# Graph network kernel, last stage: result stores moved from ScalarE's DMA queue into the queue of the loads, aggregate loaded one block later

## The chip, the cores and the metric

One core of a Trainium2 chip. The metric is the device time of one execution in microseconds (us), the median of several runs. The profile shown is of one such execution. SyncE (SP) and ScalarE (ACT) each have a DMA queue of their own here (q1 and q10 in the profile, SPq and ACTq in its rows); indirect transfers go through GpSimd's (q0). All of them are carried out by the core's 16 DMA engines.

## The reference

`x` has 100,000 rows (nodes) of 256 float32; `src`, `dst` are 25,000 edges, sorted by `dst`. Two graph layers follow each other, each with a residual and a row-wise layer norm:

```python
# layer 0: GIN convolution with batch norms over the 100,000 rows
agg = segment_sum(h[src], dst, N);  z = (1 + eps_gin) * h + agg
t = relu(batchnorm(z @ W1 + b1, g1, bt1))
out = relu(batchnorm(t @ W2 + b2 + h, g2, bt2))
x = layernorm(x + out)
# layer 1: sparse aggregation of a linear map
support = x @ W.T
out = segment_sum(edge_weight[:, None] * support[src], dst, N)
x = layernorm(x + out)
```

## The kernel before

The kernel is a row of stages with a barrier between them: a first segment sum into the table `agg`, a pass for the statistics of the first batch norm, a long pass with both dense layers that leaves the array `ubuf` (what the second batch norm is applied to), a message stage that adds weighted rows into the table `agg2`, and the last stage. Only the last stage is changed. It runs from about 4591 us of the span to its end.

The last stage goes over the rows in 98 blocks: `NE` is 97, blocks 0 to 96 have 128 partitions of `EG` = 8 rows of 256 values, 1 MiB in each array, and block 97 has `TE` = 84 partitions. For each block three arrays are loaded, each 1 MiB: `un` from `ubuf`, `xn` from `x`, `an` from `agg2`; the result is written from `an` to `out` (`out_dram` in the rows), 1 MiB again. Each of the three tiles has `EBUF` = 4 buffers, so block b uses buffer b mod 4. The trace names `agg2` as `agg`. The work on a block b, each engine in its own order:

- TensorE: `turn` (L1276) transposes `un` in two halves into `ut`; `back` (L1287) transposes the two halves back into `wr` after the relu. In a step the order is turn(b, 0), back(b-1, 1), turn(b, 1), back(b, 0).
- ScalarE: `relu` (L1311) applies the second batch norm and relu, channel by channel, on the transposed half; `scaled` (L1336) multiplies the centred `xn` by the inverse deviation; `deviation` (L1319, L1320); `result` (L1325) does the last scale and shift in `an` and counts `e_out`.
- VectorE: `add_x` (L1425) adds `wr` to `xn` half by half, `stats` (L1430) are the layer-norm statistics, `add_agg` (L1442) adds the scaled `xn` to `an` and counts `e_v` (2 a block), and short vector operations (L1394 to L1412) make the inverse deviations. In its step b VectorE does add_x(b), stats of block b, then add_agg and the second statistics of block b-2.

DMAs are ordered by the queue of their issuer and by semaphores. SyncE issues the loads. Its iteration b (before) is: wait until un of block b-4 is turned (`e_ut`), issue un[b] (L1259); wait until add_agg(b-4) is done (`e_v`), issue xn[b] (L1261); wait until the store of block b-6 has landed (`e_stored`), issue the aggregate an[b-2] (L1254). ScalarE issues the store of block b-4 in its step b, between the first relu and `scaled` (L1331); the wait there is for `e_out`, its own result. A wait in an engine's queue holds all that stands behind it in that queue.

Of the kernel before, what the change touches and what calls it, by code (L numbers as in the profile page):

```python
# [19 lines left out]
EBUF = 4  # L20
# [23 lines left out]
def over(eng, lo, hi, unroll, step):  # L44

    first = max(lo, 2 * unroll)
    n = (hi - first) // unroll  # L50
    if n < 2:
        first, n = hi, 0
    for b in range(lo, first):
        step(b, b % unroll, b // unroll)
    if n:
        with eng.Fori(0, n) as i:
            for s in range(unroll):
                b = first + s
                step(i * unroll + b, b % unroll, i + b // unroll)
    for b in range(first + n * unroll, hi):  # L60
        step(b, b % unroll, b // unroll)
# [13 lines left out]
def row_blocks(ap, sh, G=G):  # L75

    n = sh.N // (128 * G) * (128 * G)
    full = ap[0:n, :].rearrange("(b p g) d -> b p (g d)", p=128, g=G)
    tail = ap[n:sh.N, :].rearrange("(p g) d -> p (g d)", g=G)
    return full, tail  # L80


def block_of(views, b, P):
    full, tail = views
    return full[bass.ds(b, 1)].rearrange("a p d -> (a p) d") if P == 128 else tail


def gnn(nc, x, src, dst, ew, W1, b1, g1, bt1, W2, b2, g2, bt2, eps_gin, LW, out):
    sh = Shapes(x.shape[0], x.shape[1], W1.shape[1], src.shape[0])
    N, D, H, E, C, NG, NB, TP = sh.N, sh.D, sh.H, sh.E, sh.C, sh.NG, sh.NB, sh.TP  # L90
    KD, KH, NE, TE = sh.KD, sh.KH, sh.NE, sh.TE
# [7 lines left out]
    xve, agg2ve, uve, outve = (row_blocks(t, sh, EG) for t in (x, agg2, ubuf, out))  # L99
    whole = ExitStack()  # L100
    with whole:
        def sb(name, shape, dt, scope=whole):
            return scope.enter_context(nc.sbuf_tensor(name, shape, dt))
# [4 lines left out]
        def sem(name):  # L108
            return whole.enter_context(nc.semaphore(name))
# [118 lines left out]
        with ph, nc.Block() as block:  # L228
            @block.sync
            def _(sp):  # L230
                sp.wait_ge(consts_made, 1)

                def zero(z, slot, use):
                    sp.dma_start(agg_z[bass.ds(z, 1)].rearrange("a p r -> (a p) r"), zrows[:, :]).then_inc(table_zeroed, 16)

                over(sp, 0, sh.NZ, RING, zero)
                sp.wait_ge(table_zeroed, 16 * sh.NZ)
                for s in range(XRING):
                    sp.wait_ge(sums_ready, min(3 * s + 1, NG))
                    sp.dma_start(xb[s][:, :, :].rearrange("p g d -> p (g d)"), block_of(xv, s, 128)).then_inc(x_loaded[s], 16)  # L240
# [982 lines left out]
        an = [sb(f"an{s}", [128, EG, D], f32, ph) for s in range(EBUF)]  # L1223
# [7 lines left out]
        e_stored = [sem(f"e_stored{s}") for s in range(EBUF)]  # L1231
# [9 lines left out]
        e_out = sem("e_out")  # L1241

        def sweep(eng, step, lo=0):

            over(eng, lo, NE, EBUF, lambda b, s, u: step(b, s, u, 128))
            step(NE, NE % EBUF, NE // EBUF, TE)

        with ph, nc.Block() as block:
            @block.sync
            def _(sp):  # L1250
                def load_agg(b, s, u, P):
                    if not isinstance(b, int) or b >= EBUF:
                        sp.wait_ge(e_stored[s], u * 16)
                    sp.dma_start(an[s][0:P].rearrange("p g d -> p (g d)"), block_of(agg2ve, b, P)).then_inc(e_al[s], 16)  # L1254

                def load(b, s, u, P):
                    if not isinstance(b, int) or b >= EBUF:
                        sp.wait_ge(e_ut, b * 2 - 2 * EBUF + 2)
                        sp.dma_start(un[s][0:P].rearrange("p g d -> p (g d)"), block_of(uve, b, P)).then_inc(un_loaded[s], 16)  # L1259
                        sp.wait_ge(e_v, b * 2 - 2 * EBUF + 2)  # L1260
                        sp.dma_start(xn[s][0:P].rearrange("p g d -> p (g d)"), block_of(xve, b, P)).then_inc(xn_loaded[s], 16)  # L1261
                    load_agg(b - 2, (s - 2) % EBUF, u + (s - 2) // EBUF, 128)
                sweep(sp, load, 2)
                load_agg(NE - 1, (NE - 1) % EBUF, (NE - 1) // EBUF, 128)
                load_agg(NE, NE % EBUF, NE // EBUF, TE)

            @block.tensor
            def _(pe):
# [33 lines left out]
            @block.scalar  # L1302
            def _(act):
                def relu(b, half, P):

                    h2 = b * 2 + half
                    n = 4 * P
                    act.wait_ge(e_ut, h2 + 1)
                    after(act, e_wr, h2 - 1)
                    for h in range(KD):  # L1310
                        last = nc.scalar.activation(wt[half][:, h, 0:n], ut[half][:, h * 512:h * 512 + n], ACT.Relu,  # L1311
                                                    bias=cols2[:, KD + h:KD + h + 1], scale=cols2[:, h:h + 1])
                    last.then_inc(e_wt, 1)

                def deviation(b, j, s, P):

                    act.wait_ge(e_s[j], b + 1)
                    m2 = est[0:P, j, s % 2].rearrange("p q (e c) -> p (q e) c", c=3)[:, :, 2]
                    nc.scalar.activation(esd[0:P, j, s % 2, 1, :], m2, ACT.Identity, bias=epsc[0:P, :], scale=1.0 / D)  # L1319
                    nc.scalar.activation(esd[0:P, j, s % 2, 0, :], m2, ACT.Sqrt, bias=epsc[0:P, :], scale=1.0 / D).then_inc(e_sd[j], 1)  # L1320

                def result(b, s, P):
                    act.wait_ge(e_c[1], b * 5 + 5)
                    for g in range(EG):
                        last = nc.scalar.activation(an[s][0:P, g, :], an[s][0:P, g, :], ACT.Identity,  # L1325
                                                    bias=ers[0:P, 1, s % 2, 2, g:g + 1], scale=ers[0:P, 1, s % 2, 0, g:g + 1])
                    last.then_inc(e_out, 1)

                def store(b, s, P):
                    act.wait_ge(e_out, b + 1)  # L1330
                    act.dma_start(block_of(outve, b, P), an[s][0:P].rearrange("p g d -> p (g d)")).then_inc(e_stored[s], 16)  # L1331

                def scaled(b, s, P):
                    act.wait_ge(e_c[0], b * 4 + 4)
                    for g in range(EG):
                        last = nc.scalar.activation(xn[s][0:P, g, :], xn[s][0:P, g, :], ACT.Identity,  # L1336
                                                    scale=ers[0:P, 0, s % 2, 0, g:g + 1])
                    last.then_inc(e_x1, 1)

                def step(b, s, u, P=128, nextP=128):  # L1340
                    relu(b + 1, 0, nextP)
                    store(b - 4, s, 128)
                    scaled(b - 1, (s - 1) % EBUF, 128)
                    deviation(b, 0, s, P)
                    relu(b + 1, 1, nextP)
                    result(b - 3, (s - 3) % EBUF, 128)
                    deviation(b - 2, 1, s - 2, 128)
                relu(0, 0, 128)
                relu(0, 1, 128)
                for b in range(4):  # L1350
                    relu(b + 1, 0, 128)
                    if b >= 1:
                        scaled(b - 1, b - 1, 128)
                    deviation(b, 0, b, 128)
                    relu(b + 1, 1, 128)
                    if b >= 3:
                        result(b - 3, b - 3, 128)
                    if b >= 2:
                        deviation(b - 2, 1, b - 2, 128)
                over(act, 4, NE - 1, EBUF, step)  # L1360
                step(NE - 1, (NE - 1) % EBUF, None, 128, TE)
                store(NE - 4, (NE - 4) % EBUF, 128)
                scaled(NE - 1, (NE - 1) % EBUF, 128)
                deviation(NE, 0, NE, TE)
                result(NE - 3, (NE - 3) % EBUF, 128)
                deviation(NE - 2, 1, NE - 2, 128)
                scaled(NE, NE % EBUF, TE)
                store(NE - 3, (NE - 3) % EBUF, 128)
                result(NE - 2, (NE - 2) % EBUF, 128)
                deviation(NE - 1, 1, NE - 1, 128)  # L1370
                store(NE - 2, (NE - 2) % EBUF, 128)
                result(NE - 1, (NE - 1) % EBUF, 128)
                deviation(NE, 1, NE, TE)
                store(NE - 1, (NE - 1) % EBUF, 128)
                result(NE, NE % EBUF, TE)
                store(NE, NE % EBUF, TE)
                for s in range(EBUF):
                    act.wait_ge(e_stored[s], ((NE - s) // EBUF + 1) * 16)

            @block.vector  # L1380
            def _(dve):
# [110 lines left out]
```

## Time and profile before

| | |
|---|---|
| median of 3 runs | 5858.88 us (5853.59 to 5861.79) |
| the profiled execution | 5861.64 us |
| its span | 5859.9 us, so 1.7 us lie outside it |
| last stage, first issue to end of span | 4591 to 5860 us |
| mean granted TensorE clock over the span | 0.88 |

The span runs from the first to the last instruction. PE is TensorE, PEld its weight loads, DVE VectorE, ACT ScalarE, POOL GpSimd, SP SyncE. A name with q behind it (SPq, ACTq) is the engine's instruction queue, where DMAs are issued.

### The profile page before, as it was taken

The page shows a single profiled execution, that of the slowest core. Times are in us where ns is not written, and L with a number is a line of the kernel's source. Part 1 is how long each engine was busy: PE and PEld are TensorE (multiplying, and loading weights), DVE is VectorE, ACT ScalarE, POOL GpSimd, SP SyncE. Part 2 cuts the span into 40 slices and gives each one's busy share as a digit, 9 for nine tenths or more (in the row PEclk, how much of TensorE's full clock was granted, in tenths as well). Part 3 has the DMA queues.
Part 4 walks back from the last instruction along what each step waited for, and adds up shares of the span by engine and source line. Part 5 has one row for each costly group of instructions (what it writes and reads, how often), then busy time and mean ns, then how long its engine had stood idle before and what let it go on. Part 6 is the DMA issues. An engine that isn't in the chain of part 4 may idle for free. (4 is left out here: it accounts for less than half of the span.)

```text
span 5859.9 us, 89512 instructions
## 1 busy us (share of the span) xinstructions
PE 4257.9 (73%) x26732; PEld 3077.2 (53%) x26732; DVE 4077.3 (70%) x7028; ACT 3044.4 (52%) x5296; POOL 2511.9 (43%) x1483
## 2 busy tenths in 40 slices
PE   0266666688799999999999999977766444544443
PEld 0124444344467777777777777755555344444443
DVE  0264344699867777777777777766665578888877
ACT  0000000244356666666666666644443588888888
POOL 0007777200046666666666666668887100000000
PEclk9997777899999999999999999988898676666666
DMA  9705544799845555555555555545566599999997
GB/s 413 303 11 104 94 79 80 230 410 410 334 158 206 206 219 207 205 207 215 210 204 208 212 214 204 208 138 115 114 127 146 177 327 325 332 333 329 326 329 275
DMA packets 341962, 1309.89 MB, mean 224 GB/s; under 512 B 45705, under 2 KB 97668, under 8 KB 266828
## 3 DMA queue, kind: packets, MB, share of 16 engines
q1 hardware_dynamic: 211166, 973.80, 46.0%
q0 software_dynamic: 84672, 128.51, 12.1%
q10 hardware_dynamic: 46078, 207.03, 8.6%
q8 instruction: 21, 0.34, 0.0%
q14 instruction: 25, 0.20, 0.0%
HBM read 821.77 MB, written 487.39 MB: 223 GB/s over the span
## 5 line engine op out<-in xcount | busy, mean ns | idle before, releaser
L829 DVE TENSOR_TENSOR tl<-tf,th 128x512 f16<-128x512 f32 (+1 forms) x784 | 1058.8, 1407 | 262.4 <-ACT th L782 262.4
L900 POOL TENSOR_TENSOR usum<-usum,ub 128x1024 f32<-128x1024 f32 x196 | 643.8, 3284 | 667.8 <-DVE ub L842 667.7
L742 PE MATMUL pc<-w2h,th 128*128 128x256 f16 x3136 | 854.8, 273 | 1.4 <-DVE ub L842 1.4
L744 PE MATMUL pc<-w2h,tl 128*128 128x256 f16 x3136 | 854.8, 273 | 0.0
L743 PE MATMUL pc<-w2l,th 128*128 128x256 f16 x3136 | 854.8, 273 | 0.0
L1276 PE MATMUL ut<-ident,un 128*128 128x128 f32 x1568 | 334.2, 385 | 592.9 <-DMA un<-ubuf 552.2
L779 ACT ACTIVATE tf<-pt,bias,scale 128x512 f32<-128x512 f32 (+1 forms) x784 | 611.5, 780 | 9.6 <-PE pt L732 9.6
L782 ACT ACTIVATE th<-pt,bias,scale 128x512 f16<-128x512 f32 (+1 forms) x784 | 616.4, 786 | 0.0
L794 ACT ACTIVATE sq<-ub 128x1024 f32<-128x1024 f32 x196 | 207.2, 1057 | 782.2 <-DVE ub L842 782.2
L1276 PEld LDWEIGHTS ut<-ident,un 128*128 128x128 f32 x1568 | 287.9, 207 | 617.0 <-issue 433.2
L903 POOL TENSOR_TENSOR qsum<-qsum,sq 128x1024 f32<-128x1024 f32 x196 | 548.3, 2798 | 0.0
L263 ACT COPY sums<-comb 128x512 f32<-128x512 f32 x98 | 57.4, 586 | 800.9 <-PE comb L429 624.7
L732 PE MATMUL pt<-zh,w1h 128*128 128x512 f16 x1568 | 466.8, 379 | 5.4 <-issue 3.0
L732 PE MATMUL pt<-zl,w1h 128*128 128x512 f16 x1568 | 466.8, 379 | 0.0
L584 PE MATMUL pg<-zz 128*128 128x512 f16 (+1 forms) x1568 | 396.5, 352 | 96.5 <-DVE zz L508 96.5
L732 PE MATMUL pt<-zh,w1l 128*128 128x512 f16 x1568 | 466.5, 379 | 0.0
L1425 DVE TENSOR_TENSOR xn<-wr,xn 128x1024 f32<-128x1024 f32 x196 | 238.1, 1215 | 269.6 <-PE wr L1287 269.5
L1336 ACT ACTIVATE xn<-xn,ers 128x256 f32<-128x256 f32 (+1 forms) x784 | 323.6, 496 | 187.4 <-DVE ers L1407 187.3
L286 POOL DMA_INDIRECT rows_x<-in_x,picked x196 | 198.5, 1013 | 480.3 <-DVE picked L373 420.9
L1325 ACT ACTIVATE an<-an,ers 128x256 f32<-128x256 f32 (+1 forms) x784 | 396.2, 589 | 12.5 <-DVE ers L1412 6.7
L221 PE MATMUL keyrow<-diag,ones 128*128 128x256 f32 x392 | 196.7, 599 | 262.0 <-DVE diag L215 262.0
L429 PE MATMUL comb<-rows_x,sel 128*128 128x256 f32 x784 | 293.9, 540 | 122.3 <-DMA rows_x<-in_x,picked 122.1
(185 smaller groups left out, 9852.0 us busy)
## 6 DMA issues: line engine op xcount, KB each, us to landing
agg<-zrows SPq DMA_DIRECT2D x196, 1024.0 KB, 18.7
xb<-in_x SPq DMA_DIRECT2D x195, 512.0 KB, 9.5
ab<-agg SPq DMA_DIRECT2D x195, 512.0 KB, 8.8
xc<-in_x SPq DMA_DIRECT2D x195, 512.0 KB, 4.7
ac<-agg SPq DMA_DIRECT2D x195, 512.0 KB, 5.5
ubuf<-ub ACTq DMA_DIRECT2D x195, 512.0 KB, 4.7
un<-ubuf SPq DMA_DIRECT2D x97, 1024.0 KB, 11.6
xn<-in_x SPq DMA_DIRECT2D x97, 1024.0 KB, 6.6
```

The source lines that it names most:

```text
L584: nc.tensor.matmul(pg[h][:, 0:2 * D - h * 128], w, m, start=False, stop=False, skip_group_check=True)
L732: last = nc.tensor.matmul(pt[m][:, 0:n], w, mv, start=(j == 0), stop=(j == len(terms) - 1))
L742: nc.tensor.matmul(o, th[s][:, k, c], w2h[:, k, :], start=(k == 0), stop=False)
L743: nc.tensor.matmul(o, th[s][:, k, c], w2l[:, k, :], start=False, stop=False)
L744: last = nc.tensor.matmul(o, tl[s][:, k, c], w2h[:, k, :], start=False, stop=(k == KH - 1))
L779: nc.scalar.activation(tf[:, m, 0:n], pt[m][:, 0:n], ACT.Relu, bias=bias1[:, m:m + 1], scale=scale1[:, m:m + 1])
L782: nc.scalar.activation(th[b2][:, m, 0:n], pt[m][:, 0:n], ACT.Relu, bias=bias1[:, m:m + 1], scale=scale1[:, m:m + 1]).then_inc(relu_done, 1)
L829: nc.vector.tensor_tensor(tl[s][:, m, 0:n], tf[:, m, 0:n], th[s][:, m, 0:n], ALU.subtract).then_inc(tl_ready, 1)
L900: nc.gpsimd.tensor_tensor(usum[0:P], usum[0:P], ub[s][0:P], ALU.add).then_inc(usum_done, 1)
L903: nc.gpsimd.tensor_tensor(qsum[0:P], qsum[0:P], sq[0:P], ALU.add).then_inc(u_summed, 1)
L1276: last = nc.tensor.transpose(ut[half][:, h * 512 + g * P:h * 512 + g * P + P], un[s][0:P, half * 4 + g, h * 128:(h + 1) * 128], ident[0:P, ...
L1325: last = nc.scalar.activation(an[s][0:P, g, :], an[s][0:P, g, :], ACT.Identity, bias=ers[0:P, 1, s % 2, 2, g:g + 1], scale=ers[0:P, 1, s % ...
```

## The change

ScalarE no longer issues the stores. SyncE does, in line with the loads. SyncE's iteration b is now: un[b]; xn[b]; the aggregate an[b-3] instead of an[b-2], after the wait for the store of block b-7; then the store of block b-6, after the wait for `e_out` of that block. The last blocks and the final waits move to SyncE as well. The number of DMAs, their sizes and all computation stay the same.

```diff
@@ SyncE, last stage
                         sp.wait_ge(e_v, b * 2 - 2 * EBUF + 2)
                         sp.dma_start(xn[s][0:P].rearrange("p g d -> p (g d)"), block_of(xve, b, P)).then_inc(xn_loaded[s], 16)
-                    load_agg(b - 2, (s - 2) % EBUF, u + (s - 2) // EBUF, 128)
-                sweep(sp, load, 2)
-                load_agg(NE - 1, (NE - 1) % EBUF, (NE - 1) // EBUF, 128)
-                load_agg(NE, NE % EBUF, NE // EBUF, TE)
+                    load_agg(b - 3, (s - 3) % EBUF, u + (s - 3) // EBUF, 128)
+                    if not isinstance(b, int) or b >= 6:
+                        store(b - 6, (s - 6) % EBUF, 128)
+
+                def store(b, s, P):
+                    sp.wait_ge(e_out, b + 1)
+                    sp.dma_start(block_of(outve, b, P), an[s][0:P].rearrange("p g d -> p (g d)")).then_inc(e_stored[s], 16)
+
+                sweep(sp, load, 3)
+                for d in (2, 1, 0):
+                    b = NE - d
+                    load_agg(b, b % EBUF, b // EBUF, 128 if d else TE)
+                    store(b - 3, (b - 3) % EBUF, 128)
+                for d in (2, 1, 0):
+                    b = NE - d
+                    store(b, b % EBUF, 128 if d else TE)
+                for s in range(EBUF):
+                    sp.wait_ge(e_stored[s], ((NE - s) // EBUF + 1) * 16)
@@ ScalarE, last stage
-                def store(b, s, P):
-                    act.wait_ge(e_out, b + 1)
-                    act.dma_start(block_of(outve, b, P), an[s][0:P].rearrange("p g d -> p (g d)")).then_inc(e_stored[s], 16)
-
                 def step(b, s, u, P=128, nextP=128):
                     relu(b + 1, 0, nextP)
-                    store(b - 4, s, 128)
                     scaled(b - 1, (s - 1) % EBUF, 128)
...
-                store(NE, NE % EBUF, TE)
-                for s in range(EBUF):
-                    act.wait_ge(e_stored[s], ((NE - s) // EBUF + 1) * 16)
```

SyncE's queue at the top of the last stage's loop, where each iteration issued three DMAs (the store, L1268, is a fourth in each iteration now):

```order
 L1254 DMA an<-agg 128x2048
+L1267 REGISTER_ALU
+L1268 ISA
+L1268 DMA out_dram<-an 128x2048
 L1258 ISA
 L1259 ISA
```

The store stands between the aggregate's load and the next block's `un` load. At the end of the stage, behind the last blocks' loads, SyncE's queue differs in this way:

```order
 L1259 DMA un<-ubuf 84x2048
 L1261 DMA xn<-in_x 84x2048
-L1254 DMA an<-agg 128x2048 x2
+L1254 DMA an<-agg 128x2048
+L1268 DMA out_dram<-an 128x2048
+L1254 DMA an<-agg 128x2048
+L1268 DMA out_dram<-an 128x2048
+L1254 DMA an<-agg 128x2048
+L1268 DMA out_dram<-an 128x2048
 L1254 DMA an<-agg 84x2048
+L1268 DMA out_dram<-an 128x2048 x3
+L1268 DMA out_dram<-an 84x2048
```

Three full aggregate loads are left after the last `un` and `xn` loads instead of two, each with a store behind it, and all stores of the last blocks follow here.

## Rows read from the trace of the kernel before

**Rows 1.** Last stage: busy us of each engine, granted clock, DMA share, GB/s
```profile
core 0: us, PE busy (x) PEld busy (x) DVE busy (x) ACT busy (x) POOL busy (x), PEclk, DMA share, GB/s
...
4650.00:5800.00 1150.00, 540.58 (x2876) 502.86 (x2876) 925.23 (x1890) 969.10 (x2160) 0.00 (x0) 0.69 0.92 328
```

**Rows 2.** Chain that ended last, window 5205:5262: start, length in us, what
```profile
5210.20 1.96 PE ut L1276 x8
...
5226.62 8.79 DMA out_dram<-an
5235.63 0.33 SPq L1254
...
5236.33 12.44 DMA un<-ubuf
...
5248.90 1.97 PE ut L1276 x8
```

**Rows 3.** Timeline of about one block, all engines: start, length in us, what
```profile
5203.96 3.30 ACT L1336 ACTIVATE xn<-xn,ers 128x256 f32<-128x256 f32 x8 [2.55 <-DVE ers L1407]
...
5206.90 0.33 SPq L1261 DMA_DIRECT2D xn<-in_x  x1
...
5209.06 4.04 ACT L1325 ACTIVATE an<-an,ers 128x256 f32<-128x256 f32 x8
...
5210.41 0.33 SPq L1254 DMA_DIRECT2D an<-agg  x1
...
5211.03 0.33 SPq L1259 DMA_DIRECT2D un<-ubuf  x1
...
5213.26 0.34 ACTq L1331 DMA_DIRECT2D out_dram<-an  x1
5213.40 1.43 ACT L1311 ACTIVATE wt<-ut,cols 128x512 f32<-128x512 f32 x2
...
5217.81 1.21 DVE L1442 TENSOR_TENSOR an<-xn,an 128x1024 f32<-128x1024 f32 x1
...
5220.26 0.33 SPq L1261 DMA_DIRECT2D xn<-in_x  x1
...
5223.72 1.96 PE L1276 MATMUL ut<-ident,un 128*128 128x128 f32 x8 [7.47 <-DMA un<-ubuf]
```

**Rows 4.** SyncE's waits in 4650:5860: total us, times, longest
```profile
SPq L1261 <- DVE an L1442: 740.9, 91, 9.0
SPq L1254 <- DMA out_dram<-an: 287.9, 93, 9.3
```

**Rows 5.** DMA in 4650:5800, and its queues: packets, MB, share of engine time
```profile
DMA packets 51837, 377.53 MB, mean 328 GB/s; under 512 B 5757, under 2 KB 5757, under 8 KB 5757
...
q1 hardware_dynamic: 38871, 283.08, 72.9%
q10 hardware_dynamic: 12960, 94.38, 19.4%
```

**Rows 6.** DMA queue in 1150:1450, where only loads run
```profile
q1 hardware_dynamic: 33754, 122.90, 102.6%
```

**Rows 7.** DMA rate in 20:280 in 40 slices, where zeros are stored
```profile
GB/s 421 418 426 425 424 429 427 432 424 424 427 427 431 426 422 426 425 424 420 422 417 421 418 421 421 416 422 417 421 421 416 423 415 419 423 247 26 26 16 0
```

**Rows 8.** DMA rate in 2006:2018 in 40 slices; two zero stores behind two loads
```profile
GB/s 0 0 0 191 0 218 232 410 410 410 437 437 410 437 369 369 287 259 314 519 437 437 437 410 437 437 437 410 410 437 437 437 437 437 410 314 301 232 109 55
...
agg<-zrows SPq DMA_DIRECT2D x2, 1024.0 KB
```

**Rows 9.** DMA issues: engine, count, KB each, median us from issue to landing
```profile
out_dram<-an ACTq DMA_DIRECT2D x97, 1024.0 KB, 9.7
...
rx<-xdst SPq DMA_DIRECT2D x98, 256.0 KB, 2.7
```

**Rows 10.** Third and last issue of xn at L1261, timeline of SyncE
```profile
4644.33 0.33 SPq L1261 DMA_DIRECT2D xn<-in_x  x1
...
5807.05 0.33 SPq L1261 DMA_DIRECT2D xn<-in_x  x1
```

More of the change, by code:

```diff
@@ L1361, in _ @@
                 step(NE - 1, (NE - 1) % EBUF, None, 128, TE)
-                store(NE - 4, (NE - 4) % EBUF, 128)
                 scaled(NE - 1, (NE - 1) % EBUF, 128)
@@ L1367, in _ @@
                 scaled(NE, NE % EBUF, TE)
-                store(NE - 3, (NE - 3) % EBUF, 128)
                 result(NE - 2, (NE - 2) % EBUF, 128)
                 deviation(NE - 1, 1, NE - 1, 128)
-                store(NE - 2, (NE - 2) % EBUF, 128)
                 result(NE - 1, (NE - 1) % EBUF, 128)
                 deviation(NE, 1, NE, TE)
-                store(NE - 1, (NE - 1) % EBUF, 128)
                 result(NE, NE % EBUF, TE)
-                store(NE, NE % EBUF, TE)
-                for s in range(EBUF):
-                    act.wait_ge(e_stored[s], ((NE - s) // EBUF + 1) * 16)
             @block.vector
```

## The prediction

> **What bounds the kernel now.** Everything outside the last stage is the same before and after, so I read that stage only. First the table of stages. In 1150 us of it VectorE is busy for 925.23 us, ScalarE for 969.10, TensorE for 540.58, while the DMA engines have a share of 0.92 and move 328 GB/s [rows 1]. No compute engine is full; the transfers nearly are. That alone would say "bound by DMA", and then the queue of a store would not matter. So the second thing to read is how fast these DMA engines are elsewhere in the same kernel. Where only loads run, 122.90 MB pass in 300 us, 410 GB/s [rows 6]; where zeros are stored, the slices show about 422 [rows 7]. 328 is below both. The loads' queue takes 72.9% of the engines' time for 283.08 MB, the stores' queue 19.4% for 94.38 MB [rows 5]: per MB that is 47.4 us of one engine (0.729 x 16 x 1150 / 283.08) for loads against 40.1 (1.026 x 16 x 300 / 122.90) in the stage of loads, and 37.8 for stores. The loads lose about a sixth here.
>
> Third, the chain that ended last. It goes from the first transpose of a `un` (5210.20) to the store issued at 5226.62, which is in flight for 8.79 us; its landing releases the aggregate's load (L1254); behind that, in SyncE's queue, stands the next `un` load, issued at 5236.33, in flight for 12.44; and the next transpose of the chain starts at 5248.90 [rows 2]. The last issue of `xn` is 94th of L1261, the third is at 4644.33 and the last at 5807.05, so 91 blocks take 1162.72 us, 12.78 us each [rows 10]. The piece of chain above is 38.70 us, three blocks of 12.90. So the step is set by a loop of latencies through two DMAs, in which the store's landing holds back a `un` load that has nothing to do with it. SyncE's waits agree: 287.9 us at L1254 for the landing of the store, 93 times; the 740.9 us at L1261 wait for `e_v` [rows 4].
>
> **The change, part by part.** I call T the time at which SyncE issues `xn`, which is when add_agg has ended; one T is 5206.90, the next 5220.26 [rows 3].
>
> *Before.* At T + 3.5 the aggregate goes out, at T + 4.1 the next `un`, at T + 6.4 the store from ScalarE. The store then shares the engines with `un`.
>
> *The aggregate's wait.* Now it is for the store of block b-7, which went out in SyncE's previous iteration, about one step earlier. Median flight of a store is 9.7 us [rows 9], the step is 11 or more, so it should have landed at T, and the 287.9 us of waiting go. The aggregate goes out at about T + 0.6 rather than T + 3.5 (two issues of SyncE with nothing to wait for between them are 0.6 us apart, 5210.41 and 5211.03 [rows 3]).
>
> *The store.* `result` of a block runs from 5209.06 to 5213.10, T + 6.2 at its end [rows 3]. The store in iteration b is that of the block before, ready 12.78 - 6.2 = 6.6 us ahead of T. So the new wait on `e_out` costs nothing, and the store goes out near T + 1.2. Against before, a block's store starts about 7 us later; nothing but the buffer's next load waits for it.
>
> *The next un.* It goes out near T + 1.8 instead of T + 4.1, but it is now the fourth of a first-in, first-out queue: `xn`, `an`, store, `un`. It lands when all four have passed: T + S + 2.05, where S is the time that the DMA engines take for the block's 4 MiB (4.194 MB), and 2.05 is a fixed part: `rx` with 256 KB takes 2.7 us from issue to landing, of which 0.64 is 0.262 MB at 410 GB/s [rows 6, 9]. From the start of the transposes of that `un` (5210.20) to the next T (5220.26) it takes 10.06 us [rows 2, 3]. As the `un` issued behind one T is needed for the T after the next, the new loop is two blocks long:
>
> 2 x step = S + 2.05 + 10.06, so step = (S + 12.11) / 2, and never less than S.
>
> *S from both sides.* At least: three loads of 1.049 MB at 410 GB/s (2.56 us each) and a store at 422 (2.49), 10.16 us. At most: what the same 4 MiB occupy now, 0.92 x 12.78 = 11.76 us; that is if loads stay as slow as they are beside stores. Which end? In the one place where q1 has stores behind loads (2006 to 2018), the rate dips once to 287, 259, 314 in slices of 0.3 us and then returns to 410 to 437 [rows 8]; one change of direction cost about 0.3 us there. With two changes a block that is 10.7; the other direction and the rows of the stage itself are less kind. I take the middle, S = 10.96, and a step of 11.53 us. The ends give 11.13 and 11.94.
>
> *Cover for the engines.* ScalarE's loop, from one `scaled` (5203.96) through deviation, relu, result, to the end of the next relu (5214.83), is 10.87 us without a wait [rows 3]; VectorE is busy 925.23 / 90 = 10.3 us a block (377.53 MB are 90 blocks) [rows 1, 5]. Both fit under 11.53, so they don't set the step, but ScalarE has only 0.7 us left. The issue of the store in ScalarE's queue (0.34 us, beside the relu at 5213.40) goes; I cost that at nothing, since ScalarE waits 2.55 us a block for VectorE's `ers` [rows 3].
>
> *The aggregate one block later.* Its cover is what the change spends. Before, an[b-2] was issued at T + 3.5 and first read more than a whole step after; now an[b-3] is issued at T + 0.6 and read by the add_agg just before the next T, 2.45 us ahead of it (5217.81 to 5220.26 [rows 3]). It lands behind `xn`, at T + 0.6 + 2 x 2.56 + 2.05 = T + 7.8, and with the slow loads (47.4 us per MB over 16 engines is 3.1 us each) at T + 8.9; it is needed at T + 11.53 - 2.45 = T + 9.1. It is covered, by 0.2 to 1.3 us. Without the cover every further microsecond goes into the step.
>
> *Start and end.* The first two blocks of the stage have no stores and stay as they are. At the end three aggregate loads follow the last `un`, each behind the landing of a store issued just before; such a round takes 0.6 + 2.56 + 2.49 + 2.05 = 7.7 us against a block's 10 or so there. Hidden; zero.
>
> *Sum.* 91 blocks x (12.78 - 11.53) = 114 us. Against the profiled execution's 5861.6 that gives 5748; that execution was 2.8 us above the median of 5858.9, so 5745 as a median. The ends of S: 91 x 1.65 = 150 and 91 x 0.84 = 76, so 5709 to 5783.
>
> **A rule against this change.** First the rows: the DMA share is 0.92 already [rows 1], and if the mix of loads and stores has its price whoever issues them, the 4 MiB go on taking 12.78 us and the sum is 5859. The Trainium skill, "DMA: Bandwidth & Descriptors", section "Issuing engines are not separate DMA queues", says that DMAs of all issuers end up on the same 16 engines and interleave, and that the choice of issuer saves little more than issue time on the sequencer. By that rule alone the move is worth at most ScalarE's 0.34 us a block, which is hidden. The trace agrees that the engines are shared; what it shows besides is a wait between two queues, and that is what the sum counts.
>
> **Rivals.**
>
> *No change: the mix sets the rate.* For it: share 0.92, and reads at 47.4 us per MB in this stage. Against it: the same DMA engines do 410 and 422 on either kind [rows 6, 7], and the last chain passes through a wait that the change removes. 5859 us as a median.
>
> *One drained queue per block.* In one queue a load may stand until the store ahead of it has landed. That adds the fixed 2.05 once: S = 12.21, the step is 12.21, the gain 91 x 0.57 = 52, 5807 us. Nothing in the trace has a load right behind a store under full load, so it can't be excluded.
>
> *Slower: drained at both changes of direction.* S = 10.16 + 2 x 2.05 = 14.26 and the step is that, 91 x 1.48 = 135 us more, 5994. It decides from S = 12.78 on, that is when the two changes of direction in a block cost over 2.6 us together; as the store's and the aggregate's wait stand ahead of `un` in the queue, such a loss can't be passed round as it was with two queues. Against it: the single dip of 0.3 us [rows 8].
>
> *Faster than forecast: ScalarE sets the step.* If `un` arrives earlier than the formula says, the floor is 10.87: 91 x 1.91 = 174, 5685 us. Against it: 10.16 is already the best S, and gives 11.13.
>
> **How the numbers follow.** Forecast (S within its bounds) 0.62; one drain 0.10; floor of ScalarE 0.08; no change 0.10; slower 0.10. The likeliest case has its own range, 5709 to 5783. For 8 in 10 I add the one drain with a margin above it and the floor below: 5685 to 5820. A measurement of this kernel can tell about 0.2% (12 us) from no change. Faster by more than that: 0.62 + 0.10 + 0.08 = 0.80; within it 0.10; slower 0.10.
>
> **What the profile after would show.** Right, if the issues of `xn` are 11.1 to 11.9 us apart in the stage; SyncE's wait at the aggregate for the store is nearly gone, and what is left is the one on `e_v`; the rate in the stage is 350 to 375 GB/s; TensorE still waits for `un`, but less; ScalarE is busy for over 0.9 of the stage. Wrong in the step on the aggregate, if VectorE shows idle time before L1442 with a DMA as its releaser. Wrong in S, if the rate stays near 330 with a DMA share near 1, or the share falls while the flights grow. Wrong in the end, if the last `xn` issue to the end of the span takes more than its 52.9 us (5859.9 - 5807.05).

## The result and the profile after

The change made the kernel slower: median 5945.71 us (5918.05 to 5956.58, 4 runs) against 5860.34 (5853.59 to 5864.49), ratio 1.014 with a 95% interval of 1.0102 to 1.0178. I had forecast 5745 us, with a chance of 0.1 for slower.

The profiled execution took 5953.2 us. Its stage, in the columns of [rows 1]:

```profile
4650.00:5800.00 1150.00, 496.69 (x2661) 453.90 (x2659) 864.45 (x1748) 899.27 (x2002) 0.00 (x0) 0.69 0.85 304
```

Every engine is less busy than before, and so are the DMA engines: a DMA share of 0.85 for 0.92, and 304 GB/s for 328. The queues in the same stretch, answering to [rows 5] and [rows 9], with the median flights from issue to landing:

```profile
DMA packets 48025, 349.69 MB, mean 304 GB/s; under 512 B 5343, under 2 KB 5343, under 8 KB 5343
...
q1 hardware_dynamic: 48019, 349.62, 84.7%
...
xn<-in_x SPq DMA_DIRECT2D x84, 1024.0 KB, 7.5
an<-agg SPq DMA_DIRECT2D x83, 1024.0 KB, 10.8
out_dram<-an SPq DMA_DIRECT2D x83, 1024.0 KB, 12.7
```

The issue of `xn`, all 94 with the first and last start, gives the step: (5897.0 - 4619.9) / 93 = 13.73 us, over the whole stage, where the kernel before has (5807.1 - 4623.3) / 93 = 12.73.

```profile
L1261 SPq DMA_DIRECT2D xn<-in_x x94: 328/333/343, 4619.9 to 5897.0; - x94
```

SyncE's waits, answering to [rows 4]:

```profile
SPq L1261 <- DVE an L1444: 1045.7, 91, 12.1
SPq L1254 <- DMA out_dram<-an: 26.7, 3, 10.1
SPq L1268 <- ACT an L1339: 18.8, 3, 8.1
```

The wait for the store is gone as forecast (287.9 us to 26.7), the new wait for `e_out` costs nothing in the steady part (18.8 us in 3 waits), and all of it and more has come back in the wait for `e_v` (740.9 us before, 1045.7 now). VectorE now has a wait that it did not have before, in nearly every block:

```profile
DVE an L1444 <- DMA an<-agg: 114.2, 94, 3.3
```

The chain that ended last (answering to [rows 2]) no longer passes through a store or a `un`. It is the aggregate, block after block:

```profile
5203.17 0.33 SPq L1261
...
5203.69 10.52 DMA an<-agg
...
5214.31 0.06 DVE an L1444
...
5215.64 1.10 DVE an L1444
5216.76 0.33 SPq L1261
...
5217.40 10.44 DMA an<-agg
```

T is 5203.17; the aggregate is issued 0.5 us later, flies 10.5 us, add_agg and the short steps in it take 2.4, and that is the next T. I had the aggregate landing at T + 7.8 to 8.9; it lands at T + 11.0. SyncE's four issues of that block stand close together (timeline):

```profile
5203.17 0.33 SPq L1261 DMA_DIRECT2D xn<-in_x  x1
5203.69 0.33 SPq L1254 DMA_DIRECT2D an<-agg  x1
5204.12 0.38 SPq L1268 DMA_DIRECT2D out_dram<-an  x1
5205.19 0.34 SPq L1259 DMA_DIRECT2D un<-ubuf  x1
```

and this is the rate from 5203 to 5217, in 40 slices of 0.35 us:

```profile
GB/s 23 47 23 328 70 23 398 374 351 398 445 421 398 375 351 187 140 328 70 328 351 234 398 351 375 445 421 398 468 445 398 398 445 445 398 445 304 164 23 47
```

Three things are to be seen. The queue is nearly dry at T (23 to 47 GB/s, which is one or two of 16 engines). Then one load passes at about 400. Then, in slices 16 to 22, comes a load at 70 to 351: by its place in the queue, the aggregate. The store and `un` behind it run at about 420.

The DMA share splits the step of 13.73 us: the engines are busy for 0.85 x 13.73 = 11.7 us and idle for 2.1. Before they were busy for 0.92 x 12.73 = 11.7 and idle for 1.0. So the 4 MiB occupy the engines for as long as before, at the upper bound of S (11.76); what has grown is the time in which they have little or nothing to do.

### The profile page after: what moved, and what is told of

Its sections match the earlier page's. It is cut to its first block and busy times, and to the rows that moved or that the text cites. A ratio compares the mean times of both kernels' runs of the same rounds, so it can differ in the third digit from the quotient of the medians.

```text
span 5951.5 us, 89512 instructions
## 1 busy us (share of the span) xinstructions
PE 4249.2 (71%) x26732; PEld 3063.2 (51%) x26732; DVE 4089.4 (69%) x7028; ACT 3046.5 (51%) x5296; POOL 2511.1 (42%) x1483
## 5 line engine op out<-in xcount | busy, mean ns | idle before, releaser
L842 DVE SCALAR_TENSOR_TENSOR ub<-pc,xc 128x1024 f32<-128x1024 f32 x196 | 240.1, 1225 | 204.1 <-PE pc L744 204.1
```

## The experiments

The steps below are (last minus first issue of `xn` in the profiled execution) / 93, or / 96 where only the DMAs of 97 blocks are left; the order of issue is that of SyncE in one iteration.

| kernel | queue of the store | median or single time, us | ratio to before, 95% | step, us |
|---|---|---|---|---|
| before | ScalarE | 5860 | | 12.73 |
| changed | SyncE | 5945.71 | 1.014 (1.0102 to 1.0178) | 13.73 |
| agg_late | ScalarE | 5833.45 | 0.9964 (0.9945 to 0.9983) | 12.64 |
| queue_only | SyncE | 5964.52 | 1.0176 (1.0159 to 1.0193) | 13.77 |
| agg_first | SyncE | 5787.97 | 0.988 (0.9863 to 0.9896) | 11.89 |
| swap_xn | SyncE | 5970.16 | 1.0192 (1.0167 to 1.0217) | 13.93 |
| un_ahead | SyncE | 5773.68 | 0.9835 (0.9807 to 0.9864) | 11.88 |
| agg_first_act | ScalarE | 5666.16 | 0.9669 (0.9653 to 0.9685) | 10.64 |
| half_store | SyncE | 5721.19 | one run | 11.25 |

**The two parts of the change apart: agg_late and queue_only.**

```diff
# agg_late: before, with
-                    load_agg(b - 2, ...)
+                    load_agg(b - 3, ...)
# queue_only: changed, iteration in this order, aggregate of block b-2
+  un[b]; store(b - 6); wait e_v, xn[b]; wait e_stored, load_agg(b - 2)
```

> One part alone: stores stay on ScalarE's queue as before, only the aggregate is loaded one block later (an[b-3] in SyncE's iteration b). Theory 'aggregate late' (in the changed kernel VectorE waits before L1444 for the aggregate in every step, and the chain T, aggregate's landing, add_agg, next T is the step of 13.8 us): the same chain exists here, so 5920 to 5950 us, and VectorE waits for DMA an. Theory 'one queue' (loads and stores in line take longer per block than in two queues): the wait for the store in SyncE's queue goes and nothing is lost, 5780 to 5860. Theory 'slowest DMA engine' (one of the 16 is busy all the time and sets the step): as before within 15 us, 5845 to 5875, with the waits only shifted.

> The other part alone: stores go through SyncE's queue, but the aggregate is loaded two blocks behind as before; in an iteration SyncE issues un, the store of block b-6, xn, then an[b-2] after that store has landed. Theory 'aggregate late': no wait of VectorE for the aggregate, 5850 to 5870. Theory 'one queue': 13.5 us or more a block, 5920 to 5960. Theory 'slowest DMA engine': depends on what the mix in one queue costs that engine; 5860 if its time per block is that of before.

The aggregate one block later alone takes the wait for the store out of SyncE's queue, and gains 0.4% (95%: 0.2 to 0.6):

```profile
SPq L1261 <- DVE an L1443: 986.8, 91, 12.5
...
SPq L1254 <- DMA out_dram<-an: 19.5, 2, 12.1
...
DVE an L1443 <- DMA an<-agg: 64.0, 60, 3.9
```

So removing the stall that I had read off the chain was worth some 20 to 30 us and not 114: nearly all of its 287.9 us went into the wait behind it, for `e_v` (740.9 to 986.8). The time falls where "one queue" had it, but VectorE does wait for the aggregate in 60 blocks, as "aggregate late" said: that loop exists here too, and is not long enough to make the kernel slower.

The store in SyncE's line alone costs 1.8%; the time is 5 us above the range of "one queue", the step as it had it. Its chain is a store in flight, then the next aggregate, `un` and store:

```profile
5193.40 12.64 DMA out_dram<-an
5206.05 0.33 SPq L1254
...
5206.67 0.33 SPq L1263
...
5207.19 12.34 DMA out_dram<-an
```

The store stands behind two loads and flies 12.4 us (median; 9.7 in ScalarE's queue before), and the aggregate is issued only when it has landed: in this order it is the store issued in the same iteration. "Aggregate late" is refuted as the only cause: here it isn't late (VectorE has no wait for it), and the step is the same 13.8, by another loop.

**Order in one queue: agg_first, swap_xn, un_ahead.**

```diff
# agg_first: changed, with the aggregate and the store ahead of xn and its wait
   un[b]
-  wait e_v, xn[b]
   load_agg(b - 3); store(b - 6)
+  wait e_v, xn[b]
# swap_xn: changed, with xn and the aggregate exchanged behind the wait
   wait e_v
-  xn[b]
   load_agg(b - 3)
+  xn[b]
   store(b - 6)
# un_ahead: agg_first, with un one block earlier
-  un[b]
+  un[b + 1]
```

> The changed kernel with one move in SyncE's queue: the aggregate's load and the store go out before the wait for add_agg and before xn, so the aggregate no longer depends on the T just before it. Theory 'aggregate late': the chain is cut, the step falls to 12.8 or under, 5780 to 5860 us, no wait of VectorE for DMA an. Theories 'one queue' and 'slowest DMA engine': the bytes in line take their 13.8 us as before, 5930 to 5960, and VectorE or TensorE waits for another load instead.

> The changed kernel with two neighbours in SyncE's queue exchanged: behind the wait for add_agg, the aggregate goes out ahead of xn (which VectorE reads only two steps later). All four DMAs still leave together at T, in one queue. Theory 'aggregate late': xn's 1 MiB, 2.6 us at least and 5.0 us on the DMA engine that lags, is off the loop T, aggregate, add_agg, next T; the step falls from 13.8 to the loop through un, (12.0 + 12.1) / 2 = 12.1, so 5790 us (5770 to 5830). Rival 'the burst into a drained queue sets the step': all four still start at T, nothing changes, 5930 to 5960.

> The version with the aggregate first, in one queue, with un also issued one block earlier (un[b+1] in iteration b, ahead of the wait for add_agg). Theory 'latency loops': the loop of two blocks through un (13.0 us flight, 10 us from its landing to T, measured step 12.0) is cut, and the step becomes the time of the transfers or ScalarE's 10.9; 11.2 to 11.9 us a block, 5710 to 5780. Theory 'transfers set it' (DMA share was 0.97): 12.0 stays, 5780 to 5800.

agg_first is as forecast by "aggregate late", swap_xn is not: with `xn` off the loop the aggregate's median flight falls to 7.6 us and VectorE's wait for it to 7.0 us, yet the step stays, because the chain goes over to the store in the same line (its landing, the aggregate's issue, the next store):

```profile
5196.01 13.08 DMA out_dram<-an
...
5209.11 0.33 SPq L1254
...
5210.01 13.13 DMA out_dram<-an
```

The three slow versions (changed, queue_only, swap_xn) have the DMA share in common, 0.83 to 0.85. agg_first lets the DMAs out in two pairs 4 us apart, and the queue does not run dry. Here are queue_only, swap_xn and agg_first:

```profile
4650.00:5700.00 1050.00, 443.55 (x2432) 424.15 (x2432) 781.02 (x1597) 819.34 (x1824) 0.00 (x0) 0.68 0.84 303
...
4650.00:5700.00 1050.00, 434.33 (x2400) 416.01 (x2400) 770.32 (x1572) 808.98 (x1800) 0.00 (x0) 0.69 0.83 300
...
4650.00:5700.00 1050.00, 544.35 (x2812) 494.80 (x2813) 904.78 (x1848) 949.00 (x2114) 0.00 (x0) 0.69 0.97 351
```

Share times step gives the time for which a block occupies the engines: 11.6 us in queue_only, 11.6 in swap_xn, 11.5 in agg_first, and 11.7 in the kernel before and in the changed one. Among these it hardly differs. (agg_late, with 0.88, has 11.1.) The idle rest does: 2.2, 2.4 and 0.4 us, against 1.0 before and 2.1 in the changed kernel.

The chain of agg_first is the loop through `un` that the prediction had derived, two blocks long:

```profile
5187.11 12.95 DMA un<-ubuf
...
5200.19 1.96 PE ut L1291 x8
...
5210.24 0.33 SPq L1265
5210.87 13.67 DMA un<-ubuf
```

From the start of the transposes to the next T it takes 10.05 us, where the prediction had 10.06. With the occupied time of 11.5 us as S the formula gives (11.5 + 12.11) / 2 = 11.8; the step is 11.89. (The mean rate can't be used for S here: 4.194 MB at 351 GB/s is the step itself.) Issuing `un` a block earlier (un_ahead) takes that loop away and gains 0.5% or less: 5774 us and a step of 11.88, at the edge between its two expectations, and the store is the chain there, in flight for 11.2 us at the median, at 350 GB/s. So the transfers leave little more to gain in this queue.

**The same order with the store in its own queue: agg_first_act.**

```diff
# agg_late, with the aggregate ahead of xn and its wait
   un[b]
-  wait e_v, xn[b]
   load_agg(b - 3)
+  wait e_v, xn[b]
```

> Stores on ScalarE's queue as before; in SyncE's iteration the aggregate an[b-3] is issued ahead of the wait for add_agg and of xn. Theory 'order': what matters is that no load that is needed within the step stands behind the wait at T; then this gives about what the same order gave in one queue, 5788 us, within 25. Theory 'one queue is better once the order is right' (no interleaving of stores with loads): 5820 to 5840, as with the aggregate late and the stores on ScalarE.

Both expectations missed: 5666 us, 3.3% faster than before. The DMA engines are full and at 394 GB/s, and ScalarE is busy for 948.72 of 950 us:

```profile
4650.00:5600.00 950.00, 580.79 (x2862) 501.91 (x2863) 917.84 (x1877) 948.72 (x2144) 0.00 (x0) 0.68 1.00 394
```

The step of 10.64 is ScalarE's own work, a little under the floor of 10.87 that the prediction had for it; the DMA engines have nothing to spare either, though the transfers alone will be seen to run at 424 GB/s.

Four rows of the table differ in two things only, and give the price of each. Moving the store into the line of the loads costs 1.1 us a block with the aggregate behind the wait (agg_late 12.64, changed 13.73) and 1.25 with it ahead (agg_first_act 10.64, agg_first 11.89), which is 1.9% and 2.2% of the time. Having the aggregate behind the wait for `e_v` costs 2.0 us with the stores on ScalarE's queue and 1.8 with all in one.

**A smaller store: half_store.**

```diff
-  dma_start(out block, an[s])
+  dma_start(out block [:, first 4 of 8 rows], an[s][:, 0:4])
```

> The changed kernel with each store cut to the first 4 of its 8 rows per partition (half of the result is not written). Theory 'slowest DMA engine' and 'one queue': that engine is busy all the time, so half a store less (4 packets of 0.31 us on it) takes 1.2 us off each step, 13.8 to 12.6, about 5835 us. Theory 'aggregate late' as a chain of latencies: the store stands behind the aggregate in the queue and is off the chain, so 13.8 us stay, 5940 us.

Both expectations missed: 5721 us. The step falls by 2.5 us, more than the 1.2 forecast for the missing bytes. The aggregate's flight falls with it, from 10.8 us,

```profile
an<-agg SPq DMA_DIRECT2D x93, 1024.0 KB, 7.7
```

which is nearly what I had computed for the whole store (7.2 to 8.3). I had called the store off the chain because it stands behind the aggregate. But it stands ahead of the `un` that is still in flight at the next T, and so ahead of the next block's aggregate. `xn`, the first of the four, lands after 4.9 us here and after 7.5 in the changed kernel.

**The transfers alone.** In these kernels the last stage has no computation, only the DMAs of 97 blocks; the store writes zeros, and the result is not computed. The streams keep two blocks outstanding (the expectation below says three); in the bursts a block's DMAs go out when the last block's have landed.

```diff
+  stream_1q:     xn, an, store, un in SyncE's queue; wait for block b-2
+  stream_2q:     the same, store in ScalarE's queue
+  stream_both:   stream_1q, VectorE and ScalarE busy on tiles of their own
+  stream_burst:  as stream_1q, wait for block b-1
+  burst_loads:   xn, an, un, no store
+  burst_last:    xn, an, un, store in one queue
+  burst_act:     xn, an, un; store at the same moment in ScalarE's queue
+  burst_act_mid: xn, an, un; store in ScalarE's queue when xn has landed
```

> The changed kernel up to the last stage, which is replaced by its DMAs alone (97 blocks: xn, an, a store of zeros, un, all from SyncE, up to three blocks outstanding; no computation, nothing else written). It measures S of the prediction by itself. My bounds were 10.16 and 11.76 us a block; with the aggregate first the stage ran at 12.0. Theory 'the chain of waits makes the step': 10.5 to 12.0 here. Theory 'one queue is slow': 13.8 here as in the changed kernel.

> The same DMAs alone, with the stores issued from ScalarE's queue beside the loads of SyncE's. Theory 'the queue of the store does not matter to the transfers': the time per block of the one-queue stream within 3%. Theory 'in line is faster': 0.5 us or more a block longer than in one queue. Theory 'in line is slower': 0.5 us or more shorter.

> The DMAs alone in one queue, but each block's four go out only when the last block's have landed, so the queue runs dry each time as it nearly does in the changed kernel; no computation. Theory 'slow packets come from starting on a drained queue': loads' packets of over 0.4 us and a block of 13 us or more (5850 us). Rival 'they come only with the computation': packets stay at 0.31 us and a block takes 9.9 + about 2.2 us of start and landing, 12.1 us, about 5770 us.

> The DMAs alone in one queue with two blocks outstanding, while VectorE adds and ScalarE copies 128x1024 float32 tiles in SBUF all the time, with nothing depending on the DMAs. Theory 'the engines' own traffic in SBUF slows the loads': over 10.3 us a block, the rate under 405 GB/s. Rival 'it does not': 9.9 us a block and 424 GB/s as in the stream without computation, 5560 us.

> DMAs alone, three loads a block (xn, an, un) on a dry queue, no store at all. In the burst of four a start costs about 0.9 us to the first packet, 2.5 us a load at full rate and about 1 us to land: 3 x 2.56 + 2.2 = 9.9 us. Theory 'the load that stands before a store is slow' (packets of 0.56 us instead of 0.31 in the second load): no slow packets here, 9.9 us a block, 5555 us. Rival 'the second load after a dry start is slow, store or not': slow packets stay, 10.9 us a block or more, 5650 us.

> The burst of four in one queue with the store last (xn, an, un, store), the next block after all four have landed. Theory 'the load before a store is slow': now un is the slow one, and the sum stays at 13.8 us a block, 5936 us. Rival 'second load after a dry start': an stays the slow one, 13.8 too, which the packets tell apart. Rival 'a load behind a store is what costs': 12.3 us, 5790 us.

> The same four DMAs on dry queues, the store issued at the same moment from ScalarE's queue. Theory 'in line costs': two queues interleave, no slow packets, 12.3 us a block, 5790 us. Theory 'the dry start costs, whichever queue': 13.8 us, 5936 us.

> The three loads leave together on a dry queue, the store follows from ScalarE's queue when xn of its block has landed, 4.8 us later, about as in the kernel before (6.4). Theory 'in line costs': 12.3 us or less, 5790 us. Theory 'a load slows when a store comes up behind or beside it': un or an has packets of 0.5 us once the store is out, 13 us, 5860 us.

| kernel | single time, us | us a block |
|---|---|---|
| stream_1q, stream_2q, stream_both | 5560.52, 5554.73, 5562.08 | 9.85, 9.85, 9.87 |
| stream_burst | 5936.38 | 13.84 |
| burst_last | 5922.36 | 13.63 |
| burst_act_mid | 5926.54 | 13.59 |
| burst_act | 5793.42 | 12.27 |
| burst_loads | 5558.51 | 9.86 |

In the steady stream neither the queue nor the engines' own work matters, and 9.85 us is less than either expectation for it and less than the prediction's least S of 10.16:

```profile
4700.00:5500.00 800.00, 0.00 (x0) 0.00 (x0) 0.00 (x0) 0.00 (x0) 0.00 (x0) 0.50 1.01 424
```

The burst takes the 13.8 us of the changed kernel with no computation at all, and its share splits the time as there: 0.84 x 13.84 = 11.6 us busy, 2.2 idle. Its rate from 5006 to 5020 and flights, the four issued from 5006.40 on:

```profile
4700.00:5500.00 800.00, 0.00 (x0) 0.00 (x0) 0.00 (x0) 0.00 (x0) 0.00 (x0) 0.50 0.84 302
...
GB/s 0 0 0 47 47 164 257 421 421 445 398 398 468 351 234 351 328 164 351 164 234 187 304 304 351 398 538 398 421 445 398 398 398 538 398 421 375 211 211 47
...
xn<-in_x SPq DMA_DIRECT2D x58, 1024.0 KB, 4.8
an<-agg SPq DMA_DIRECT2D x58, 1024.0 KB, 8.4
out_dram<-zt SPq DMA_DIRECT2D x58, 1024.0 KB, 10.4
un<-ubuf SPq DMA_DIRECT2D x58, 1024.0 KB, 12.4
```

Three loads without a store, 5004 to 5018, have no such dip, and `an` lands after 6.9 us:

```profile
GB/s 0 0 0 187 0 187 374 468 398 398 468 445 398 421 421 445 398 468 421 421 421 421 445 398 468 398 117 0 0 0 0 187 47 187 398 445 445 468 374 374
...
an<-agg SPq DMA_DIRECT2D x71, 1024.0 KB, 6.9
```

With the store last, 5007 to 5021, `an` is quick and the dip moves to `un`, the load just ahead of the store:

```profile
GB/s 0 0 70 304 0 164 421 398 374 538 468 375 328 445 374 398 515 468 375 398 398 351 304 234 304 211 211 257 234 445 445 445 445 398 398 328 164 0 0 0
...
an<-agg SPq DMA_DIRECT2D x51, 1024.0 KB, 6.9
un<-ubuf SPq DMA_DIRECT2D x51, 1024.0 KB, 10.2
```

With the store beside the loads from the start, 5007 to 5021, there is none but at the start itself:

```profile
GB/s 0 0 0 351 257 140 140 351 421 374 398 421 445 445 421 492 374 398 445 422 398 468 492 374 398 421 445 398 468 492 374 398 374 187 0 0 0 0 374 328
```

So "the load before a store is slow" holds, and "second load after a dry start" and "a load behind a store" fall. burst_act_mid, which missed the 5860 us of its nearer expectation, shows that it isn't the line as such: issued 4.8 us into the loads, from its own queue, the store slows the load in progress too (`un` lands after 11.2 us instead of 8.9, part of it shared with the store). The sum of the burst, by differences between single runs: 9.85 in the stream; 12.27 - 9.85 = 2.4 for landing and starting on a dry queue (burst_loads: 9.86 against 3/4 of 9.85, 2.5); 13.84 - 12.27 = 1.6 for the slowed load.

## Why the prediction was wrong

*What bounds the kernel.* The chain was read rightly, but a chain through a wait is not the wait's price. agg_late removes the wait and gains 0.4%.

*The aggregate's wait and the store's new wait* came out as forecast: 287.9 us to 26.7, and 18.8 us in all. *The end* was put at nothing; it takes 54.5 us from the last `xn` to the end (5951.5 - 5897.0) against 52.9, which by the prediction's own sign is a small miss, of 1.6 us. The stage starts 3.4 us earlier, so nearly all of the 91.6 us between the two spans is 93 steps of 1.00 us more.

*"The aggregate one block later" is the step that failed.* The prediction had the aggregate landing at T + 7.8 to 8.9 and needed at T + 9.1, so covered by 0.2 to 1.3 us. It lands at T + 11.0, some 2 us too late. So a loop that the prediction had called covered makes the step: T, 0.5 us to the issue, 10.4 to 10.9 in flight, 2.5 from the landing to the next T. Its sign was on record, and it came: VectorE waits for that load 94 times. The median flights show where the time went, by comparison between kernels. Without a store (burst_loads) the aggregate flies 6.9 us, near the 7.2 that the prediction had at full rate. With a store behind it (stream_burst) it is 8.4: the slowed load. In the changed kernel it is 10.8: the last block's `un` is still in flight at T, and `xn`, ahead of the aggregate, lands after 7.5 us instead of 4.8.

*"S from both sides"* was mis-sized within its bounds, and a term was missing beside it. As time for which the engines are busy, S is 0.85 x 13.73 = 11.7 us against the 10.96 that I took from the middle; the upper bound was 11.76. The formula would have given 11.9 with it, still a gain. The term that the sum does not have is the idle time of the engines, 2.1 us a block, when all four DMAs wait for one event and leave together. The dip that I found in [rows 8] may have been the slowed load in small; I priced it at 0.3 us a block instead of asking what it is.

*The loop through un*, (S + 12.11) / 2, is the chain of agg_first, with 11.8 us against a step of 11.89. In the changed kernel it was not the longest loop.

*The slower rival* had the direction, and a step of 14.26 us near the 13.73, but by another mechanism, so its size is luck. Loads behind a store do not stand: in the bursts the load ahead of it is slowed, and the dry start is paid in each block.

*The rule weighed against the change.* In the steady streams a block takes 9.85 us with the store in either queue. With this agrees what the Trainium skill, "DMA: Bandwidth & Descriptors", section "Issuing engines are not separate DMA queues", says: the DMAs of all issuers interleave on the same 16 engines. In bursts the queue of the store made 1.4 to 1.6 us a block (12.27 against 13.63 and 13.84), and in the whole kernel 1.1 to 1.25, so there the measurement decides against "no change".

*Open.* Why a store that comes up slows the load in progress, and why it does not in the steady stream. (In the slow stretch of stream_burst, 5010.5 to 5013.2, an 8 KiB packet took about 0.50 us at the mean, in stream_1q 0.31; the expectations above have 0.56 for it.) Whether it takes a dry queue is open too: agg_first, whose queue does not run dry, has its engines busy at 0.97 for only 351 GB/s, where the stream has 1.01 for 424. Why the last `un` is late on one or two engines at T is not known. How the changed kernel's 2.1 idle us divide between landing, start and that engine was not measured.

## What to carry to other kernels

The time for which transfers occupy the DMA engines is not the step. Here it was 11.7 us a block before and after; what the change added was idle time, since four DMAs waited for one event and the next such event waited for the second of them. So price the landing of each DMA in a burst by its place in the line, what stands behind it and what is still in flight, and then every loop that goes through a landing, above all one with a cover of a microsecond. Put first in a queue what the next step needs, ahead of waits that it does not depend on, and spread the issues over the step; here that gave 3.3% with the queues as they were. A store that is waited for by a later load is better not put behind loads in one line: in the two orders tried here, that cost 1.9% and 2.2%.

## What the runs showed of the hardware

In bursts on a dry queue, a load in flight was slowed when a store came up behind it, in line or from the other queue (13.59 to 13.84 us a block, 1.3 to 1.6 more than with both started together, 12.27). In the steady stream it was not (9.85). VectorE and ScalarE at work on SBUF tiles all the time took nothing from the DMAs, 424 GB/s with and without them. In the changed kernel one or two DMA engines (23 to 47 GB/s in all are left at T, where 424 GB/s are 26 for each of 16) were still at work some 2 us after the others had stopped, at a time when only the last block's `un` had not landed. The cause was not looked for.
